# A graph-attention layer on one core: the third bias as a row spread by a product, products that keep TensorE busy, moments in SBUF under one logarithm, and a new order around the scores

## The chip, the cores and the metric

The kernel runs on one core of one Trainium2 chip, in one launch, all in float32 but for the bias rows. The metric is the device time of the run in microseconds (us), the median of three runs.

## The reference, cut to what matters

`x` is (8, 2048, 128) and `adj` (8, 2048, 2048), of which only the 64x64 blocks on the diagonal are used. Per batch entry and block of k = 64 rows:

```python
Wh = h @ W
e = leaky(squeeze(Whc @ a, -1), 0.2)
scores = softmax(blocks * e[..., :, None], axis=-1)
out = einsum('bcij,bcjf->bcif', scores, Whc)
y = leaky(out @ W1 + b1, 0.01)
y = leaky(y @ W2 + b2, 0.01)
y = y @ W3 + b3
z = y + out
z = (z - mean(z)) / sqrt(var(z) + 1e-5) * ln_g + ln_b     # first norm
x = layernorm(x + z)                                       # second norm, no weights
```

## The kernel before

**Tiling.** The 16,384 rows are cut into 32 groups of 512, each four tiles of 128 rows. Every load (`xt`, `xe`, `adj`) and every result (`o`) has a ring of eight buffers; scores, probabilities and small statistics have two; the PSUM tiles `z_ps` of 512 columns have three. `at` and `xe` hold a group as two halves of 64 partitions, so each comes by two DMAs.

**One group, from stage to stage.** DVE takes e = x·(W a) per row (`e_sums`, L289), where `wa_ps` holds W a in every partition. ACT applies the leaky slope (`leaky_e`, L489). POOL multiplies the adjacency by it (`scores`, L223), DVE takes row maxima (`maxima`, L298), POOL subtracts them (`shifted_scores`, L229), ACT takes exponentials (`exponentials`, L483), DVE sums and inverts (`exp_sums` L304, `inverses` L310), POOL multiplies (`probabilities`, L216). PE turns the result (`turn`, L604), ACT copies it (`prob_copy`, L496), PE multiplies by x (`attend`, L614), ACT copies that (`sx_copy`, L504). Then PE does `layer_1` (L621), ACT `hidden_1` (L509), PE `layer_2` (L626), ACT `hidden_2` (L515). The sum z is built in `z_ps` by three sorts of product: a bias product of ones with `b3_rows` (L631), `z_of_sx` (L633) and `z_of_y2` (L639). The weights `Wc`, `W3c` and the bias have their row means taken out, so z has mean zero and its variance is the mean of its squares (`squares`, L523, on ACT).

**The two norms.** The variance of the first norm of group g and that of the second norm of group g-1 are worked on as a pair. ACT takes a logarithm of each (`first_log` L530, `second_log` L535) and then one exponential of minus half of both (`root`, L543). DVE corrects the result in three small steps (`newton_1` L333, `newton_2` L340, `newton_3` L347). DVE copies the first variance into PSUM (L316) and adds epsilon to the second (L321) ahead of that. Then DVE does `scaled_z` (L361), `r_sum` (L372), which adds `u` = x + b (`residual`, L235, on POOL), `statistics` (L379), `mean_variance` (L386) and `mean_times_rstd` (L353). POOL writes three tiles of the output and ACT the fourth (`normalised`, L243 and L550).

**What sets the order.** Nothing plans it: each engine has its own list, written out by hand, and runs it in that order; waits on counting semaphores join the lists. After a start written out call by call, a loop over n repeats, in which each engine works on other groups. ACT's body for n is: `hidden_2(n-1)`, `normalised(n-4)`, `sx_copy(n)`, `exponentials(n+2)`, `leaky_e(n+3)`, `squares(n-1)`, `hidden_1(n)`, `prob_copy(n+1)`, the two logarithms, `root(n-1)`. PE's is `z_of_sx(n)` with the bias product in front, `layer_2(n)`, `attend(n+1)`, `z_of_y2(n)`, `layer_1(n+1)`, `turn(n+2)`. The loads are issued by SP in the order of the groups, seven to eight groups ahead, and the stores too; the weights and the second half of the first `xe` are issued by ACT.

**The start.** PE turns W (L589), builds W a (L592) and W W1 (L594), and runs products of ones that nothing reads (`keep_busy`, L598). ACT takes the mean out of b3, which is loaded spread over all partitions (`third_bias`, L474 to L478), and of W3 (`third_weights`, L466 to L470). DVE splits the bias into three bf16 parts (L391 to L394) and copies three rows of them (L397 to L399).

## Time and profile before

| | |
|---|---|
| median of three runs | 190.47 us (190.04 to 191.26) |
| the profiled execution | 190.18 us, with a span of 188.4 us |
| PE (matmul) busy | 168.9 us, 90% of the span, 1009 instructions |
| PE weight load busy | 127.0 us, 67% |
| DVE busy | 163.2 us, 87%, 1007 instructions |
| ACT busy | 161.4 us, 86%, 619 instructions |
| POOL busy | 139.7 us, 74%, 236 instructions |
| moved by DMA | 30.12 MB, mean 160 GB/s |

The busy times count instructions of an engine that overlap only once. Four engines are between 74% and 90% busy, so a share says little here. In the steady part PE is written as busy all the time and DVE and ACT for 97% of it. A row of the timeline reads: start in us, duration in us, engine, line of the kernel, operation, what it writes and reads, the count, and in brackets how long the engine sat idle before it and which instruction ended that. Two rows of one engine whose starts are closer than the first one's duration show instructions that overlap in its pipeline, so the distance of the starts is what an instruction costs its engine, and the duration is what the next engine waits for.

### The profile page before, as it was taken

The page shows a single profiled execution, that of the slowest core. Times are in us where ns is not written, and L with a number is a line of the kernel's source. Part 1 is how long each engine was busy: PE and PEld are TensorE (multiplying, and loading weights), DVE is VectorE, ACT ScalarE, POOL GpSimd, SP SyncE. Part 2 cuts the span into 40 slices and gives each one's busy share as a digit, 9 for nine tenths or more (in the row PEclk, how much of TensorE's full clock was granted, in tenths as well). Part 3 has the DMA queues.
Part 4 walks back from the last instruction along what each step waited for, and adds up shares of the span by engine and source line. Part 5 has one row for each costly group of instructions (what it writes and reads, how often), then busy time and mean ns, then how long its engine had stood idle before and what let it go on. Part 6 is the DMA issues. An engine that isn't in the chain of part 4 may idle for free. (4 is left out here: it accounts for less than half of the span.)

```text
span 188.4 us, 4529 instructions
## 1 busy us (share of the span) xinstructions
PE 168.9 (90%) x1009; PEld 127.0 (67%) x1009; DVE 163.2 (87%) x1007; ACT 161.4 (86%) x619; POOL 139.7 (74%) x236
## 2 busy tenths in 40 slices
PE   2859899999999999999999999999999999999400
PEld 1345677778777777777877777877777777777200
DVE  1485479999999999999999999999999999877780
ACT  2355799999999999999999999999999999988621
POOL 4233566688888888888988888888888888984633
PEclk9978999999999999999999999999999999999955
DMA  4889996778777657667665666676735111131113
GB/s 109 217 199 213 207 221 174 187 221 217 210 214 196 193 158 208 188 165 192 169 171 168 189 189 186 197 195 186 207 117 167 56 56 36 37 100 61 56 56 111
DMA packets 70075, 30.12 MB, mean 160 GB/s; under 512 B 20000, under 2 KB 70048, under 8 KB 70048
## 3 DMA queue, kind: packets, MB, share of 16 engines
q1 hardware_dynamic: 68480, 29.31, 59.3%
q10 hardware_dynamic: 1568, 0.53, 1.2%
q8 instruction: 8, 0.13, 0.3%
q14 instruction: 19, 0.16, 0.3%
HBM read 21.43 MB, written 8.39 MB: 158 GB/s over the span
## 5 line engine op out<-in xcount | busy, mean ns | idle before, releaser
L243 POOL TENSOR_SCALAR o<-r,rstd,nmr 128x128 f32<-128x128 f32 x96 | 41.9, 452 | 7.8 <-DVE nmr L353 7.7
L614 PEld LDWEIGHTS sx_ps<-pT,x 128*128 128x128 f32 x256 | 34.2, 195 | 15.9 <-issue 15.8
L235 POOL TENSOR_TENSOR u<-x,b_bc 128x512 f32<-128x512 f32 x32 | 40.8, 1276 | 0.0
L229 POOL TENSOR_TENSOR score<-score,smax 128x256 f32<-128x256 f32 x32 | 19.6, 612 | 25.8 <-DVE smax L298 25.8
L639 PE MATMUL z_ps<-W3c,y 128*128 128x128 f32 x256 | 37.0, 288 | 1.7 <-ACT y L515 1.7
L361 DVE SCALAR_TENSOR_TENSOR z_ps<-z_ps,rstd,g_bc 128x128 f32<-128x128 f32 x128 | 36.2, 351 | 0.2
L523 ACT ACTIVATE sq_junk<-z_ps 128x128 f32<-128x128 f32 x128 | 33.6, 276 | 1.9 <-PE z_ps L639 1.6
L614 PE MATMUL sx_ps<-pT,x 128*128 128x128 f32 x256 | 34.7, 280 | 0.5 <-ACT pT L496 0.5
L639 PEld LDWEIGHTS z_ps<-W3c,y 128*128 128x128 f32 x256 | 31.0, 191 | 6.1 <-ACT y L515 1.8
L633 PEld LDWEIGHTS z_ps<-Wc,sx 128*128 128x128 f32 x256 | 33.6, 192 | 1.5 <-issue 0.3
L289 DVE CUSTOM_DVE_ANT_0 e_junk<-xe,own_ps 128x128 f32<-128x128 f32 x128 | 32.9, 280 | 1.1 <-DMA xe<-in_x 1.1
L633 PE MATMUL z_ps<-Wc,sx 128*128 128x128 f32 x256 | 33.7, 275 | 0.0
L626 PE MATMUL y_ps<-y,W_sb 128*128 128x512 f32 x64 | 33.0, 597 | 0.0
L621 PE MATMUL y_ps<-sx,WW 128*128 128x512 f32 x64 | 32.8, 595 | 0.0
L379 DVE BATCH_NORM_STATS2 stats<-r 128x6 f32<-128x128 f32 x128 | 27.6, 278 | 0.0
L523 ACT ACTIVATION_READ_ACCUMULATOR sq_junk<-z_ps 128x1 f32 x128 | 26.4, 207 | 0.0
L223 POOL TENSOR_TENSOR score<-adj,e_lk 128x256 f32<-128x256 f32 x32 | 19.7, 615 | 6.8 <-DMA adj<-in_adj 4.7
L496 ACT ACTIVATE pT<-pt_ps 64x256 f32<-64x256 f32 x64 | 24.2, 378 | 0.5 <-PE pt_ps L604 0.2
L372 DVE TENSOR_TENSOR r<-z_ps,u 128x256 f32<-128x256 f32 x64 | 23.9, 415 | 0.0
L216 POOL TENSOR_TENSOR prob<-prob,probinv 128x256 f32<-128x256 f32 x32 | 19.7, 616 | 4.8 <-DVE probinv L310 4.8
L515 ACT ACTIVATE y<-y_ps,b_sb 128x512 f32<-128x512 f32 x32 | 22.0, 687 | 1.5 <-PE y_ps L626 0.6
L509 ACT ACTIVATE y<-y_ps,b_sb 128x512 f32<-128x512 f32 x32 | 22.5, 703 | 0.7 <-PE y_ps L621 0.7
(65 smaller groups left out, 238.7 us busy)
## 6 DMA issues: line engine op xcount, KB each, us to landing
x<-in_x SPq DMA_DIRECT2D x32, 256.0 KB, 3.2
out<-o SPq DMA_DIRECT2D x32, 256.0 KB, 3.2
xe<-in_x SPq DMA_DIRECT2D x63, 128.0 KB, 3.4
adj<-in_adj SPq DMA_DIRECT2D x64, 64.0 KB, 2.9
W_sb<-in_L_gnn_W ACTq DMA_DIRECT2D x3, 64.0 KB, 3.2
xe<-in_x ACTq DMA_DIRECT2D x1, 128.0 KB, 3.0
W_sb<-in_L_gnn_W SPq DMA_DIRECT2D x1, 64.0 KB, 1.9
b_bc<-in_L_gnn_b ACTq DMA_DIRECT2D x1, 64.0 KB, 4.2
```

The costliest lines, as they stand in the source:

```text
L235: pool.tensor_tensor(u[g % 4][:, :, :], xt[g % RING][:, :, :], each_tile(b_bc), ALU.add).then_inc(u_made, 1)
L243: last = pool.tensor_scalar(o[g % RING][:, s, :], r[g % RING][:, s, :], rstd[(g + 1) % RING][:, 1, s:s + 1], nmr[g % RING][:, s:s + 1], op ...
L289: tile = V.tensor_tensor_reduce(out=e_junk[:, s, :], in0=xe[g % RING][:, s, :], in1=wa_ps, scale=1.0, scalar=0.0, op0=ALU.mult, op1=ALU.ad ...
L361: last = V.scalar_tensor_tensor(z_ps[g % 3][:, s, :], z_ps[g % 3][:, s, :], rstd[g % RING][:, 0, s:s + 1], g_bc[:, :], op0=ALU.mult, op1=A ...
L379: last = V.bn_stats(stats[g % 2][:, s, :], r[g % RING][:, s, :])
L496: last = S.activation(pT[g % 2][half, :, k, :].rearrange("p (t h) i -> p t h i", h=2), pt_ps[half, 0:2 * P].rearrange("p (h t i) -> p t h ...
L523: last = S.activation(sq_junk[:, s, :], z_ps[g % 3][:, s, :], ACT.Square, scale=F ** -0.5, accum_out=var1[g % 2][:, s:s + 1])
L614: last = T.matmul(sx_ps[:, s * P:(s + 1) * P], xt[g % RING][:, s, :], pT[g % 2][:, s, :, :].rearrange("p t i -> p (t i)"), start=True, sto ...
L621: T.matmul(y1_ps[:, :], WW1[:, :], sx[g % 2][:, :], start=True, stop=True).then_inc(l1_done, 1)
L626: T.matmul(y2_ps[:, :], W2_sb[:, :], y1[g % 2][:, :], start=True, stop=True).then_inc(l2_done, 1)
L633: T.matmul(z_ps[g % 3][:, s, :], sx[g % 2][:, s * P:(s + 1) * P], Wc[:, :], start=False, stop=False)
L639: last = T.matmul(z_ps[g % 3][:, s, :], y2[g % 2][:, s * P:(s + 1) * P], W3c[:, :], start=False, stop=s == TG - 1)
```

## The change

`b3` is loaded as one row and spread over the partitions by a product on PE (`b3_ps`), together with W W1, and the centred bias and its remainders lie in PSUM. ACT's part of it waits for both products. DVE takes the bias apart ahead of the exponential sums of group 0 and copies the three rows ahead of the maxima of group 1. `keep_busy` is called from the start, and with other counts. The second half of the first adjacency load is issued by ACT behind its half of `xe`; W2, b1 and b2 are issued behind the first exponential, ln_b and ln_g behind the first `prob_copy`. On ACT `hidden_1(0)` stands ahead of `leaky_e(2)` and `hidden_2(0)` ahead of `leaky_e(3)`; the sequence that the loop repeats is the same but for the logarithms.

The mean squares and the means and variances go into an SBUF tile `moments`, [128, 2, 4, 2]. One logarithm with epsilon as its bias reads both variances of a pair; one DVE copy brings the 16 columns to PSUM, where the three correcting steps and `mean_times_rstd` read them. On DVE that copy stands behind `exp_sums`, and `newton_1` and `newton_2` each one place of `e_sums` later. On POOL `normalised(n-4)` comes behind `scores(n+3)`. On PE the bias product of group n+1 comes between `attend(n+1)` and `z_of_y2(n)`.

```diff
--- before.py
+++ after.py
...
@@ -102,6 +102,10 @@
         own_ps = ps("own_ps", [P, 512])
         wa_ps = own_ps[:, 0:F]
+
+
+        WW1_ps, b3_ps = y2_ps[:, 0:F], y2_ps[:, F:2 * F]
+        b3c_ps, b3_rest, b3_rest2 = (y1_ps[:, F * i:F * (i + 1)] for i in range(3))
         small = lambda at, n: [own_ps[:, at + n * i:at + n * (i + 1)] for i in range(2)]
         stat_ps = small(144, 4 * TG)
         half_ps = small(176, 2 * TG)
...
@@ -161,18 +164,21 @@
         @block.sync
         def _(sync):
+            def halves_of(g):
+
+                return range(2 if g else 1)
+
             def load_xe(g):
                 if real(g):
                     wait(sync, e_summed, g - RING)
-
-                    for t in range(2 if g else 1):
+                    for t in halves_of(g):
                         sync.dma_start(xe[g % RING][BLK * t:BLK * t + BLK, :, :],
                                        half_rows_of(g, t)).then_inc(xe_loaded[g % RING], 16)
             def load_adj(g):
                 if real(g):
                     wait(sync, scaled, g - RING)
-                    for t in range(2):
+                    for t in halves_of(g):
                         sync.dma_start(at[g % RING][BLK * t:BLK * t + BLK, :, :],
                                        blocks_of(g, t)).then_inc(adj_loaded[g % RING], 16)
...
@@ -252,8 +259,8 @@
             scores(3)
             shifted_scores(3)
             for n in range(1, LAST):
+                scores(n + 3)
                 normalised(n - 4)
-                scores(n + 3)
                 shifted_scores(n + 3)
                 if n == 1:
                     pool.wait_ge(b_loaded, 32)
...
@@ -310,16 +317,12 @@
                     V.reciprocal(pinv[g % 2][:, :], psum_[g % 2][:, :]).then_inc(inv_made, 1)
-            def first_variance(g):
-                if real(g):
-                    wait(dve, var1_made, g)
-                    V.tensor_copy(stat(g, 1)[:, 0, :], var1[g % 2][:, :]).then_inc(var1_copied, 1)
-
-            def second_variance(g):
-                if real(g):
-                    wait(dve, mv_made, g, 2)
-                    V.tensor_scalar(var2[g % 2][:, :], stat(g + 1, 1)[:, 1, :], EPS, None,
-                                    op0=ALU.add).then_inc(var2_made, 1)
+            def moments_copy(g):
+                if real(g) or real(g - 1):
+                    wait(dve, var1_made, min(g, GROUPS - 1))
+                    wait(dve, mv_made, g - 1, 2)
+                    V.tensor_copy(stat_ps[g % 2], moments[g % 2][:, :, :, :].rearrange("p k s j -> p (k s j)")
+                                  ).then_inc(moments_copied, 1)
             def norms(g):
                 return slice(0 if real(g) else 1, 2 if real(g - 1) else 1)
...
@@ -383,19 +385,21 @@
                 if real(g):
                     wait_half(dve, stats_made, g, half)
                     for s in range(2 * half, 2 * half + 2):
-                        last = V.bn_aggr(stat_ps[(g + 1) % 2][:, 2 * (TG + s):2 * (TG + s) + 2], stats[g % 2][:, s, :])
+                        last = V.bn_aggr(moments[(g + 1) % 2][:, 1, s, :], stats[g % 2][:, s, :])
                     last.then_inc(mv_made, 1)
-            def third_bias_parts():
+            def third_bias_high():
                 dve.wait_ge(b3c_made, 1)
-                then(V.tensor_copy(b3_hi[:, :], b3c[:, :]))
-                then(V.tensor_tensor(b3_rest[:, :], b3c[:, :], b3_hi[:, :], ALU.subtract))
-                then(V.tensor_copy(b3_mid[:, :], b3_rest[:, :]))
-                then(V.tensor_tensor(b3_rest2[:, :], b3_rest[:, :], b3_mid[:, :], ALU.subtract))
+                then(V.tensor_copy(b3_hi[:, :], b3c_ps))
+                then(V.tensor_tensor(b3_rest, b3c_ps, b3_hi[:, :], ALU.subtract))
+
+            def third_bias_low():
+                then(V.tensor_copy(b3_mid[:, :], b3_rest))
+                then(V.tensor_tensor(b3_rest2, b3_rest, b3_mid[:, :], ALU.subtract))
             def third_bias_rows():
-                V.tensor_copy(b3_rows[0:1, :], b3_hi[0:1, :]).then_inc(b3_made, 1)
-                V.tensor_copy(b3_rows[32:33, :], b3_mid[32:33, :]).then_inc(b3_made, 1)
+                V.tensor_copy(b3_rows[0:1, :], b3c_ps[0:1, :]).then_inc(b3_made, 1)
+                V.tensor_copy(b3_rows[32:33, :], b3_rest[32:33, :]).then_inc(b3_made, 1)
                 V.tensor_copy(b3_rows[64:65, :], b3_rest2[64:65, :]).then_inc(b3_made, 1)
             def e_half(g, half):
@@ -406,13 +410,14 @@
             e_half(0, 1)
             centre(0, W_sb, Wc, Wc_made)
             maxima(0)
+            third_bias_high()
+            third_bias_low()
             exp_sums(0)
             inverses(0)
             e_half(1, 0)
             e_half(1, 1)
-            third_bias_parts()
+            third_bias_rows()
             maxima(1)
-            third_bias_rows()
             e_half(2, 0)
             exp_sums(1)
             inverses(1)
@@ -426,15 +431,14 @@
             e_half(4, 0)
             e_half(4, 1)
             for n in range(1, LAST):
-                first_variance(n - 1)
-                second_variance(n - 2)
                 maxima(n + 3)
                 exp_sums(n + 2)
-                newton_1(n - 1)
+                moments_copy(n - 1)
                 e_sums(n + 4, 0)
                 inverses(n + 2)
+                newton_1(n - 1)
+                e_sums(n + 4, 1)
                 newton_2(n - 1)
-                e_sums(n + 4, 1)
                 e_sums(n + 4, 2)
                 newton_3(n - 1)
                 e_sums(n + 4, 3)
@@ -455,12 +459,12 @@
             S = nc.scalar
             act.dma_start(a_sb[:, :], a[:, :]).then_inc(wa_loaded, 16)
             act.dma_start(xe[0][BLK:P, 0:TG, :], half_rows_of(0, 1)).then_inc(xe_loaded[0], 16)
+            act.dma_start(at[0][BLK:P, :, :], blocks_of(0, 1)).then_inc(adj_loaded[0], 16)
+            act.preload_act_table_set("natural_log_exp_and_others")
+            act.dma_start(b3_row[:, :], b3.rearrange("(o f) -> o f", o=1)).then_inc(b3_loaded, 16)
             act.dma_start(W1_sb[:, :], W1[:, :]).then_inc(w1_loaded, 16)
-            act.preload_act_table_set("natural_log_exp_and_others")
-            act.dma_start(b3_bc[:, :], everywhere(b3)).then_inc(b3_loaded, 16)
-            for dst, src in ((W3_sb, W3), (W2_sb, W2), (b1_sb, column(b1)), (b2_sb, column(b2))):
-                act.dma_start(dst[:, :], src[:, :]).then_inc(w_loaded, 16)
-            act.wait_ge(const_made, 8)
+            act.dma_start(W3_sb[:, :], W3[:, :]).then_inc(w_loaded, 16)
+            act.wait_ge(const_made, 10)
             def third_weights():
                 S.activation(W3_copy[:, :], W3_sb[:, :], ACT.Identity, accum_out=W3_sum[:, 0:1]).then_inc(W3_summed, 1)
@@ -470,12 +474,12 @@
                 S.activation(W3c[:, :], W3_copy[:, :], ACT.Identity, bias=W3_sum[:, 1:2]).then_inc(W3c_made, 1)
             def third_bias():
-                act.wait_ge(b3_loaded, 16)
-                S.activation(b3_copy[:, :], b3_bc[:, :], ACT.Identity, accum_out=b3_sum[:, 0:1]).then_inc(b3_summed, 1)
+                act.wait_ge(ww1_done, 1)
+                S.activation(b3_copy[:, :], b3_ps, ACT.Identity, accum_out=b3_sum[:, 0:1]).then_inc(b3_summed, 1)
                 act.wait_ge(b3_summed, 1)
                 S.activation(b3_sum[:, 1:2], b3_sum[:, 0:1], ACT.Copy, scale=-1.0 / F).then_inc(b3_mean_made, 1)
                 act.wait_ge(b3_mean_made, 1)
-                S.activation(b3c[:, :], b3_copy[:, :], ACT.Identity, bias=b3_sum[:, 1:2]).then_inc(b3c_made, 1)
+                S.activation(b3c_ps, b3_copy[:, :], ACT.Identity, bias=b3_sum[:, 1:2]).then_inc(b3c_made, 1)
             def exponentials(g):
                 if real(g):
@@ -518,27 +522,23 @@
             def squares(g):
                 if real(g):
                     wait(act, z_done, g)
-                    wait(act, var1_copied, g - 2)
+                    wait(act, moments_copied, g - 2)
                     for s in range(TG):
                         last = S.activation(sq_junk[:, s, :], z_ps[g % 3][:, s, :], ACT.Square, scale=F ** -0.5,
-                                            accum_out=var1[g % 2][:, s:s + 1])
+                                            accum_out=moments[g % 2][:, 0, s, 1:2])
                     last.then_inc(var1_made, 1)
-            def first_log(g):
-                if real(g):
-                    wait(act, var1_made, g)
-                    S.activation(lnv[g % 2][:, 0, :], var1[g % 2][:, :], ACT.Ln, bias=eps[:, 0:1]).then_inc(ln1_made, 1)
-
-            def second_log(g):
-                if real(g):
-                    wait(act, var2_made, g)
-                    S.activation(lnv[(g + 1) % 2][:, 1, :], var2[g % 2][:, :], ACT.Ln).then_inc(ln2_made, 1)
+            def logs(g):
+                if real(g) or real(g - 1):
+                    k = slice(0 if real(g) else 1, 2 if real(g - 1) else 1)
+                    wait(act, var1_made, min(g, GROUPS - 1))
+                    wait(act, mv_made, g - 1, 2)
+                    S.activation(lnv[g % 2][:, k, :], moments[g % 2][:, k, :, 1], ACT.Ln, bias=eps[:, 0:1]).then_inc(ln_made, 1)
             def root(g):
                 if real(g) or real(g - 1):
                     k = slice(0 if real(g) else 1, 2 if real(g - 1) else 1)
-                    wait(act, ln1_made, min(g, GROUPS - 1))
-                    wait(act, ln2_made, g - 1)
+                    wait(act, ln_made, g)
                     wait(act, rstd_made, g - 2)
                     S.activation(y0[g % 2][:, k, :], lnv[g % 2][:, k, :], ACT.Exp, scale=-0.5).then_inc(y0_made, 1)
@@ -552,24 +552,25 @@
             leaky_e(0)
             third_bias()
+            S.activation(WW1[:, :], WW1_ps, ACT.Copy).then_inc(ww1_made, 1)
             exponentials(0)
-            act.wait_ge(ww1_done, 1)
-            S.activation(WW1[:, :], y2_ps[:, 0:F], ACT.Copy).then_inc(ww1_made, 1)
+            for dst, src in ((W2_sb, W2), (b1_sb, column(b1)), (b2_sb, column(b2))):
+                act.dma_start(dst[:, :], src[:, :]).then_inc(w_loaded, 16)
+            leaky_e(1)
+            prob_copy(0)
             for dst, src in ((b_bc, ln_b), (g_bc, ln_g)):
                 act.dma_start(dst[:, :], everywhere(src)).then_inc(b_loaded, 16)
-            leaky_e(1)
-            prob_copy(0)
-            act.wait_ge(w_loaded, 16 * 4)
-            third_weights()
             exponentials(1)
             sx_copy(0)
+            act.wait_ge(w_loaded, 16 * 4)
+            hidden_1(0)
             leaky_e(2)
-            hidden_1(0)
             prob_copy(1)
+            third_weights()
             exponentials(2)
+            hidden_2(0)
             leaky_e(3)
             for n in range(1, LAST):
-                hidden_2(n - 1)
                 normalised(n - 4)
                 sx_copy(n)
                 exponentials(n + 2)
@@ -577,25 +578,31 @@
                 squares(n - 1)
                 hidden_1(n)
                 prob_copy(n + 1)
-                first_log(n - 1)
-                second_log(n - 2)
+                logs(n - 1)
                 root(n - 1)
+                hidden_2(n)
         @block.tensor
         def _(pe):
             T = nc.tensor
+
+            def keep_busy(products):
+                for _ in range(products):
+                    T.matmul(z_ps[2][:, :, :], ones[:, :], each_tile(ones), start=True, stop=True)
+
             pe.wait_ge(const_made, 4)
+            keep_busy(3)
             pe.wait_ge(wa_loaded, 32)
             T.transpose(sx_ps[:, 0:P], W_sb[:, :], ident[:, :]).then_inc(W_turned, 1)
+            keep_busy(1)
             pe.wait_ge(a_wide_made, 1)
             pe.wait_ge(WT_made, 1)
             T.matmul(wa_ps, a_wide[:, :], WT[:, :], start=True, stop=True).then_inc(wa_done, 1)
+            keep_busy(1)
+            pe.wait_ge(b3_loaded, 16)
+            T.matmul(b3_ps, ones_f[0:1, :], b3_row[0:1, :], start=True, stop=True)
             pe.wait_ge(w1_loaded, 16)
-            T.matmul(y2_ps[:, 0:F], WT[:, :], W1_sb[:, :], start=True, stop=True).then_inc(ww1_done, 1)
-
-            def keep_busy(products):
-                for _ in range(products):
-                    T.matmul(z_ps[2][:, :, :], ones[:, :], each_tile(ones), start=True, stop=True)
+            T.matmul(WW1_ps, WT[:, :], W1_sb[:, :], start=True, stop=True).then_inc(ww1_done, 1)
             def turn(g):
                 if real(g):
@@ -625,10 +632,13 @@
                     wait(pe, y1_made, g)
                     T.matmul(y2_ps[:, :], W2_sb[:, :], y1[g % 2][:, :], start=True, stop=True).then_inc(l2_done, 1)
-            def z_of_sx(g):
+            def bias_3(g):
                 if real(g):
                     wait(pe, r_made, g - 3, 2)
                     T.matmul(z_ps[g % 3][:, :, :], ones[:, :], each_tile(b3_rows), start=True, stop=False)
+
+            def z_of_sx(g):
+                if real(g):
                     for s in range(TG):
                         T.matmul(z_ps[g % 3][:, s, :], sx[g % 2][:, s * P:(s + 1) * P], Wc[:, :], start=False, stop=False)
@@ -640,19 +650,21 @@
                                         start=False, stop=s == TG - 1)
                     last.then_inc(z_done, 1)
-            keep_busy(8)
+            keep_busy(16)
             turn(0)
-            keep_busy(2)
+            keep_busy(3)
             attend(0)
-            keep_busy(2)
+            keep_busy(3)
             pe.wait_ge(ww1_made, 1)
+            pe.wait_ge(b3_made, 3)
             layer_1(0)
             turn(1)
             pe.wait_ge(Wc_made, 1)
-            pe.wait_ge(b3_made, 3)
+            bias_3(0)
             z_of_sx(0)
             layer_2(0)
             attend(1)
+            bias_3(1)
             pe.wait_ge(W3c_made, 1)
             z_of_y2(0)
             layer_1(1)
@@ -661,6 +673,7 @@
                 z_of_sx(n)
                 layer_2(n)
                 attend(n + 1)
+                bias_3(n + 1)
                 z_of_y2(n)
                 layer_1(n + 1)
                 turn(n + 2)
```

## Rows read from the trace of the kernel before

**Rows 1.** Timeline, ACT, one steady period: start us, duration us, engine, line, operation, count

```profile
147.20 0.28 ACT L523 ACTIVATE sq_junk<-z_ps 128x128 f32<-128x128 f32 x1
...
148.21 0.71 ACT L509 ACTIVATE y<-y_ps,b_sb 128x512 f32<-128x512 f32 x1
...
149.58 0.30 ACT L530 ACTIVATE lnv<-var,eps 128x4 f32<-128x4 f32 x1
...
149.78 0.19 ACT L535 ACTIVATE lnv<-var 128x4 f32<-128x4 f32 x1
...
150.05 0.21 ACT L543 ACTIVATE y<-lnv 128x8 f32<-128x8 f32 x1
...
150.28 0.69 ACT L515 ACTIVATE y<-y_ps,b_sb 128x512 f32<-128x512 f32 x1
```

**Rows 2.** Timeline, PE, the same period

```profile
146.00 1.16 PE L639 MATMUL z_ps<-W3c,y 128*128 128x128 f32 x8
147.00 1.02 PE L621 MATMUL y_ps<-sx,WW 128*128 128x512 f32 x2
...
148.08 0.38 PE L631 MATMUL z_ps<-b_rows,ones 128*128 128x512 bf16 x1
148.29 1.05 PE L633 MATMUL z_ps<-Wc,sx 128*128 128x128 f32 x8
149.19 1.02 PE L626 MATMUL y_ps<-y,W_sb 128*128 128x512 f32 x2
150.05 1.05 PE L614 MATMUL sx_ps<-pT,x 128*128 128x128 f32 x8
151.02 1.16 PE L639 MATMUL z_ps<-W3c,y 128*128 128x128 f32 x8
```

**Rows 3.** Timeline, ACT, the first iteration, where only one logarithm is taken

```profile
24.14 0.30 ACT L530 ACTIVATE lnv<-var,eps 128x4 f32<-128x4 f32 x1
24.47 0.21 ACT L543 ACTIVATE y<-lnv 128x4 f32<-128x4 f32 x1
```

**Rows 4.** Timeline, DVE and POOL, around DVE's small steps

```profile
29.74 0.17 DVE L333 SCALAR_TENSOR_TENSOR own_ps<-own_ps,y 128x8 f32<-128x8 f32 x1 [0.20 <-ACT y L543]
...
163.63 1.28 POOL L235 TENSOR_TENSOR u<-x,b_bc 128x512 f32<-128x512 f32 x1
163.78 0.13 DVE L316 COPY own_ps<-var 128x4 f32<-128x4 f32 x1
...
163.99 0.41 DVE L304 TENSOR_REDUCE probsum<-prob 128x4 f32<-128x256 f32 x1
```

**Rows 5.** Waits, 26 to 170 us: who waited for whom, us in total, times, longest

```profile
POOL score L229 <- DVE smax L298: 22.4, 27, 2.1
```

**Rows 6.** Timeline, all engines, the start

```profile
5.76 3.14 PE L598 MATMUL z_ps<-ones 128*128 128x512 bf16 x8
...
7.39 0.61 POOL L223 TENSOR_TENSOR score<-adj,e_lk 128x256 f32<-128x256 f32 x1 [4.67 <-DMA adj<-in_adj]
...
10.98 0.22 DVE L391 CAST b_hi<-b3c 128x128 bf16<-128x128 f32 x1
...
12.40 2.04 PE L614 MATMUL sx_ps<-pT,x 128*128 128x128 f32 x8 [0.45 <-ACT pT L496]
...
12.50 0.42 DVE L298 TENSOR_REDUCE smax<-score 128x4 f32<-128x256 f32 x1
...
15.42 0.21 ACT L489 ACTIVATE e_lk<-e_x 128x4 f32<-128x4 f32 x1 [0.34 <-DVE e_x L289]
...
16.36 0.69 ACT L509 ACTIVATE y<-y_ps,b_sb 128x512 f32<-128x512 f32 x1 [0.73 <-PE y_ps L621]
...
21.37 0.42 ACT L483 ACTIVATE prob<-score 128x256 f32<-128x256 f32 x1 [0.73 <-POOL score L229]
...
21.78 0.26 ACT L523 ACTIVATE sq_junk<-z_ps 128x128 f32<-128x128 f32 x1
```

**Rows 7.** Timeline, ACT, the last logarithm

```profile
182.90 0.20 ACT L535 ACTIVATE lnv<-var 128x4 f32<-128x4 f32 x1 [3.42 <-DVE var L321]
```

More of the change, by code:

```diff
@@ L56, in program @@
         a_sb, b1_sb, b2_sb = (sb(f"{n}_sb", [P, 1]) for n in ("a", "b1", "b2"))
-        g_bc, b_bc, b3_bc = (sb(f"{n}_bc", [P, F]) for n in ("g", "b", "b3"))
+        g_bc, b_bc = (sb(f"{n}_bc", [P, F]) for n in ("g", "b"))
+        b3_row = sb("b3_row", [1, F])
         WT, WW1 = sb("WT", [P, F]), sb("WW1", [P, F])
         a_wide = sb("a_wide", [P, P])
-        Wc, W3c, b3c = sb("Wc", [P, F]), sb("W3c", [P, F]), sb("b3c", [P, F])
+        Wc, W3c = sb("Wc", [P, F]), sb("W3c", [P, F])
         wmean = sb("wmean", [P, 4])
@@ L88, in program @@
         sq_junk = sb("sq_junk", [P, TG, F])
-        var1 = [sb(f"var1_{i}", [P, TG]) for i in range(2)]
-        var2 = [sb(f"var2_{i}", [P, TG]) for i in range(2)]
+        moments = [sb(f"moments{i}", [P, 2, TG, 2]) for i in range(2)]
         lnv, y0 = ([sb(f"{n}{i}", [P, 2, TG]) for i in range(2)] for n in ("lnv", "y0_"))
@@ L210, in _ @@
             for i in range(2):
+                pool.memset(moments[i][:, :, :, :], 0.0).then_inc(const_made, 1)
                 pool.memset(pT[i][:, :, :, :], 0.0).then_inc(const_made, 1)
@@ L330, in newton_1 @@
                     wait(dve, y0_made, g)
-                    wait(dve, var1_copied, min(g, GROUPS - 1))
-                    wait(dve, mv_made, g - 1, 2)
+                    wait(dve, moments_copied, g)
                     V.scalar_tensor_tensor(pair(half_ps[g % 2])[:, k, :], stat(g, 1)[:, k, :], EPS,
```

6 lines of the change are left out of this document (2 added, 4 removed).

## The prediction

> **What bounds the kernel now.** I read the table of busy times first and it settles nothing: four engines are 74% to 90% busy. The timeline of a steady period says more. The product that finishes z starts at 146.00 and again at 151.02 [rows 2], so a group costs 5.02 us, and from the first squares at 21.78 [rows 6] to those at 147.20 [rows 1] there are 25 periods of 5.017. What sets it? On ACT, `hidden_2` at 150.28 follows `root` at 150.05 by 0.23, and `root` has waited for the second logarithm, 149.78 + 0.19 = 149.97. No step of ACT's list is left that waits for much else. On PE, the z product starts 0.05 after `hidden_2` ended (150.28 + 0.69 = 150.97) [rows 1, 2]: PE, though shown busy without a break, is held there. Two more signs of it: the eight products of L614 have 0.97 until the next, those of L633, of the same size, 0.90; and the eight of L639, which start when their input comes, need 1.00 [rows 2]. So PE could go round in 5.02 - 0.07 - 0.10 = 4.85. DVE waits for `root` too, 0.20 of idle at 29.74 [rows 4], and can do 4.82. POOL stands still 22.4 us over 27 periods, 0.83 in each, for DVE's maxima [rows 5], so 4.2. ACT's list is the bound, with PE 0.17 and DVE 0.20 behind.
>
> **The change, part by part.**
>
> *One logarithm.* Now from the first logarithm to `root` 150.05 - 149.58 = 0.47 pass. In the first iteration, where only one is taken, with the same epsilon as its bias, it is 24.47 - 24.14 = 0.33 [rows 1, 3]. Eight columns in place of four cost nothing I can see (`root` takes 0.21 with either). The saving is 0.14 per group on ACT: 4.88. From below: if only the distance of the two logarithms went, 0.20, and the wait for a longer one came back with its 0.11 of extra duration, it would be 0.09, or 4.93. From above: 0.17, where PE's 4.85 stops it. I take the first iteration's rows, since they are the very sequence that the change leaves. The Trainium skill prices it otherwise: by "ScalarE: Activation LUTs", section "What ACT_TABLE_LOAD costs", an immediate bias costs 186 ns plus 0.833 ns per element, a pointer bias 93 ns more, and neighbours overlap by 93 ns. The durations agree (0.19 without the pointer, 0.30 with it); by it the logarithm that goes, which is the cheap one, is worth 0.10, an estimate from that page that would make the sum below 1.2 us smaller.
>
> *DVE.* L316 and L321 go, 163.99 - 163.78 = 0.21, one copy of 0.13 comes [rows 4]: 4.82 becomes 4.74, not the bound. `newton_1` stands later and finds `root` done; its 0.20 of waiting is used by other work. If that cover is gone it costs 0.2 of DVE, which has 0.14 to spare. `mean_variance` writes to SBUF where it wrote to PSUM: no row; between a few hundredths less and more, I take 0.
>
> *PE.* The bias product costs 0.21 (148.29 - 148.08) wherever it stands [rows 2]. Between `attend` and `z_of_y2` it fills the time in which PE waits for `hidden_2`: from L626 on, PE has 0.86 + 0.90 + 0.21 = 1.97 of products, and y2 is ready after 1.02 + 0.07 + 0.69 + 0.05 = 1.83 [rows 1, 2]. Its wait for r is for a group one nearer, which DVE finishes more than 2 us earlier: 0. The loop through both engines is then squares to `hidden_1` 1.01, on to L626 0.76, products 1.97, z 1.05 + 0.04: 4.83, and 4.94 if L626 also has to load its weights late (0.11, as L639 does now). So the period lies between 4.88 and 4.94, and since the two engines are so near each other I take 4.89.
>
> *POOL.* `normalised` behind `scores` fills the 0.83 of idleness; `shifted_scores` still waits for DVE. Output comes 0.6 later per group, inside a ring of eight: 0. If that cover went, POOL would still have 0.6.
>
> *The sum of the loop.* Of the 30 periods from the squares of group 0 to those of group 30 the first has no second logarithm already. 29 x 0.13 = 3.8 us.
>
> *The start.* The chain that ends it is that of the scores: ACT's exponential of group 3 waits 0.73 for POOL at 21.37, and the first squares follow at 21.78. Adjacency comes earlier: POOL waited 4.67 for it until 7.39 [rows 6], and the second half of it is now issued beside the first instead of behind it, worth up to 1. But ACT's part of the bias now waits for W1, which is issued behind more loads than before and which I expect at 6.7, and DVE's splitting of the bias comes behind it and ahead of the first exponential sums. I take these to cancel. Then the splitting no longer stands ahead of the maxima of group 1; it took DVE from 10.98 to 12.50, and 0.4 of that was delay for the maxima. The three row copies take part of that place, about 0.5. With a warm clock the first `attend` takes 1.05 where it took 2.04 [rows 2, 6], so `hidden_1(0)` can run at about 15.4 where it ran at 16.36. It now stands ahead of `leaky_e(2)`, which ran at 15.42: that goes to 15.4 and most of the 0.69 of `hidden_1`, say 16.0, and the scores of group 2 with it. Half of this is absorbed, since the exponential of group 2 waited for `prob_copy(1)`. `hidden_2(0)` ahead is free, as the loop waits for scores and not for y2. In all the start is 0.3 longer. Bounds: 0.6 shorter if W1 lands early, 3.0 longer by the rival below.
>
> *The end.* The last logarithm waits for L321 at 182.90 [rows 7], which goes; before that one pair passes both logarithms. About 0.25 shorter, bound 0.1 to 0.4.
>
> *Other edits.* Two more memsets of POOL end before DVE's first input has landed; the moved loads of W2, b1 and b2 have over 4 us until `hidden_1(0)`: 0 both.
>
> **The sum.** 190.18 (the execution that the rows are from; span 188.4 and 1.8 around it) - 3.8 + 0.3 - 0.25 = 186.4. That execution is 0.3 below the median of 190.47, so against the median 186.7, 2% faster.
>
> **The rivals.**
>
> *The products that keep PE busy get in the way.* Eight of them took 3.14 us, 0.39 each, against 0.21 for a product of the same columns in steady state [rows 2, 6]: they ran mostly at 1.2 GHz, not 2.4, though the clock column says full. Sixteen now stand ahead of `turn(0)`, which stands 1.4 ahead of the `attend` at 12.40 [rows 6], so near 11.0, and they start near 7.1, behind W1. At 2.4 GHz they end at 10.5, at 1.2 GHz near 13.9, half and half 12.2. For it: the first `attend`, which came behind 2 us of idle PE, ran at half speed (2.04 for 1.05). Against it: products now start at 1.6 and leave fewer gaps. It costs 1.2 to 3.0 and gives 187.9 to 189.7. By the Trainium skill, "TensorE: Matmul & The Clock Gate", Part 1, the array starts slow and sustained activity releases it, which speaks for slow first products.
>
> *PE and ACT hold each other.* L626 exposed each time, a period of 4.94: 29 x 0.08 = 2.3 in place of 3.8, 188.2.
>
> *PE is the bound already.* It is shown busy without a break, and if the 0.97 of L614 and the 1.00 of L639 were its own cost, nothing would come of the logarithm: 190.47 + 0.3 - 0.25 = 190.5. Against it stands that L639 starts exactly 0.05 behind its input.
>
> *Slower: DVE's copy waits for POOL.* The new copy stands about 0.66 behind the start of the maxima, where POOL runs `shifted_scores` and then `residual` without a gap; the old one mostly ran in POOL's idle time. If it has to wait for POOL's running instruction, about 0.44, DVE needs 4.74 + 0.44 = 5.18 per group: 30 x 0.16 = 4.8 slower, near 195. The point from which it decides is a wait of 0.14 against the new period and of 0.28 against the old. The Trainium skill, "GPSIMD Engine Reference", section 1, has POOL's SBUF interface shared with DVE instructions in a two-port mode. Against it: at 163.78 the old copy, of the same kind from SBUF to PSUM, ran in 0.13 beside `residual` that had begun at 163.63 [rows 4].
>
> **How the numbers follow.** A difference under 1% can't be told from none here, so faster is below 188.6 and slower above 192.4. The forecast has 0.53 (its own range 185.4 to 187.6), a start better than bounded 0.04, the busy products 0.14, the mutual hold 0.11, PE as the bound 0.12, DVE's copy or some other wait on DVE 0.06. Faster: 0.53 + 0.04 + half of 0.14 + 0.09 = 0.73. Slower: 0.06. The rest, 0.21, is the same. The range 185.2 to 189.8 leaves out PE as the bound, the copy, and a little below.
>
> **What would show it.** Right: the distance from logarithm to `root` 0.33, a period of 4.88 to 4.90, squares of group 0 near 22.1, the bias product leading straight into `z_of_y2`, POOL waiting in front of `shifted_scores` behind `normalised`. Wrong: a period still at 5.02, or one below 4.85, which PE's sum forbids; `turn(0)` behind 11.5 with products ahead of it; a DVE copy of more than 0.2.

## The result, and the profile after

The changed kernel takes 189.31 us in the median (187.44 to 190.53), the kernel before in the same session 190.41: a ratio of 0.9926, 95% interval 0.9904 to 0.9947. That is 0.7% faster, where 2% was forecast. The interval lies clear of 1, but the gain is under the 1% that the prediction counts as no difference. The time is inside the stated range. The profiled execution took 188.86 us with a span of 187.1, against 190.18 and 188.4.

Three stretches account for the 1.3 us of span. From the start to the first squares 23.36 us passed, where it was 21.78 [rows 6]: 1.58 more. The 30 periods from there to the squares of group 30 took 147.93 where they took 150.52: 2.59 less, a period of 4.93. From there to the end 15.8 for 16.1: 0.3 less.

A steady period of ACT and PE in the changed kernel (timeline; start us, duration us, engine, line, operation, count):

```profile
141.71 0.28 ACT L527 ACTIVATE sq_junk<-z_ps 128x128 f32<-128x128 f32 x1
...
142.72 0.70 ACT L513 ACTIVATE y<-y_ps,b_sb 128x512 f32<-128x512 f32 x1
...
144.08 0.30 ACT L536 ACTIVATE lnv<-moments,eps 128x8 f32<-128x8 f32 x1
...
144.41 0.21 ACT L543 ACTIVATE y<-lnv 128x8 f32<-128x8 f32 x1
...
144.65 0.69 ACT L519 ACTIVATE y<-y_ps,b_sb 128x512 f32<-128x512 f32 x1
```

```profile
140.40 0.38 PE L638 MATMUL z_ps<-b_rows,ones 128*128 128x512 bf16 x1
...
140.61 1.05 PE L649 MATMUL z_ps<-W3c,y 128*128 128x128 f32 x8
...
143.48 1.12 PE L633 MATMUL y_ps<-y,W_sb 128*128 128x512 f32 x2
...
144.44 1.05 PE L621 MATMUL sx_ps<-pT,x 128*128 128x128 f32 x8
...
145.33 0.38 PE L638 MATMUL z_ps<-b_rows,ones 128*128 128x512 bf16 x1
```

The logarithm is 0.33 ahead of `root`, as in [rows 3] and not 0.47 as in [rows 1]. But the place where PE waits has moved. `z_of_y2` (L649) follows the bias product without a gap now and takes 1.05, its weights loaded in time (1.16 in [rows 2]). `layer_2` (L633) takes 1.12 instead of 1.02: it starts 0.06 behind the end of `hidden_1` (142.72 + 0.70 = 143.42) and loads its weights only then (the row of the weight load stands at 143.47, where those of the products around it start at least 0.11 ahead of the product). The next period's bias product comes 4.93 after this one's.

The waits of the changed kernel over its whole span (who waited for whom, us in total, times, longest):

```profile
POOL score L230 <- ACT e_lk L493: 19.9, 31, 3.4
...
POOL score L236 <- DVE smax L305: 9.5, 32, 1.5
DVE own_ps L335 <- ACT y L543: 9.1, 33, 1.1
```

POOL's idle time of [rows 5] is now spread over two waits; it is idle time of an engine that no step of the loops below waits for. DVE still waits for `root` in front of `newton_1`, 33 times, 0.18 in the steady period.

The start of the changed kernel (timeline, all engines):

```profile
6.73 0.80 PE L605 MATMUL y_ps<-W_sb,WT 128*128 128x128 f32 x2
...
7.32 5.00 PE L591 MATMUL z_ps<-ones 128*128 128x512 bf16 x16
...
9.92 0.42 DVE L311 TENSOR_REDUCE probsum<-prob 128x4 f32<-128x256 f32 x1
...
10.63 0.61 POOL L223 TENSOR_TENSOR prob<-prob,probinv 128x256 f32<-128x256 f32 x1 [2.62 <-DVE probinv L317]
...
12.16 0.38 PE L611 MATMUL pt_ps<-ident,prob 128*128 128x128 f32 x2
...
13.49 1.13 PE L621 MATMUL sx_ps<-pT,x 128*128 128x128 f32 x8 [0.30 <-ACT pT L500]
...
16.59 0.69 ACT L513 ACTIVATE y<-y_ps,b_sb 128x512 f32<-128x512 f32 x1 [1.34 <-PE y_ps L628]
...
17.18 0.20 ACT L493 ACTIVATE e_lk<-e_x 128x4 f32<-128x4 f32 x1
...
19.31 0.42 ACT L487 ACTIVATE prob<-score 128x256 f32<-128x256 f32 x1 [0.18 <-POOL score L236]
...
23.36 0.26 ACT L527 ACTIVATE sq_junk<-z_ps 128x128 f32<-128x128 f32 x1
```

The probabilities of group 0 are there at 10.63 + 0.61 = 11.24, but PE turns them at 12.16, behind sixteen products that took 5.00. The first `attend` does run at the full clock (1.13 at a granted clock of 1.00, where it was 2.04 [rows 6] at 0.50). ACT then waits 1.34 for PE in front of `hidden_1(0)`, and `leaky_e(2)` behind it comes at 17.18, 1.76 later than before [rows 6]. The first squares are 1.58 later.

### The profile page after: what moved, and what is told of

It reads as the page before. It is cut to its first block, busy times and chain, and to the rows that moved or that the text cites. A ratio compares the mean times of both kernels' runs of the same rounds, so it can differ in the third digit from the quotient of the medians.

```text
span 187.1 us, 4565 instructions
## 1 busy us (share of the span) xinstructions
PE 170.3 (91%) x1026; PEld 127.1 (68%) x1026; DVE 159.6 (85%) x976; ACT 158.7 (85%) x588; POOL 140.6 (75%) x238
## 4 chain that ended last, share of the span: by engine, by line
PE 73%; POOL 10%; issue 6%; ACT 3%; DVE 3%; DMA 2%; ACTq 1%; POOLq 0%; DVEq 0%
PE y_ps L633 13%; PE sx_ps L621 13%; PE z_ps L649 12%; PE y_ps L628 12%; PE z_ps L643 12%; POOL o L250 5%; POOL u L242 3%; PE pt_ps L611 3%; PE z_ps L638 3%; PE z_ps L591 3%; DMA b_row<-in_L_gnn_b 2%; ACT sq_junk L527 1%; POOL score L236 1%; POOL prob L223 1%; POOL score L230 1%
## 5 line engine op out<-in xcount | busy, mean ns | idle before, releaser
L621 PEld LDWEIGHTS sx_ps<-pT,x 128*128 128x128 f32 x256 | 33.4, 191 | 15.7 <-issue 13.2
L633 PE MATMUL y_ps<-y,W_sb 128*128 128x512 f32 x64 | 35.9, 643 | 1.4 <-ACT y L513 1.3
L649 PEld LDWEIGHTS z_ps<-W3c,y 128*128 128x128 f32 x256 | 32.6, 191 | 4.8 <-ACT y L519 1.6
L649 PE MATMUL z_ps<-W3c,y 128*128 128x128 f32 x256 | 33.9, 276 | 1.6 <-ACT y L519 1.6
L296 DVE CUSTOM_DVE_ANT_0 e_junk<-xe,own_ps 128x128 f32<-128x128 f32 x128 | 34.5, 277 | 1.0 <-PE own_ps L600 1.0
L621 PE MATMUL sx_ps<-pT,x 128*128 128x128 f32 x256 | 33.8, 275 | 0.3 <-ACT pT L500 0.3
L643 PEld LDWEIGHTS z_ps<-Wc,sx 128*128 128x128 f32 x256 | 31.3, 192 | 0.5 <-issue 0.5
```

The lines of the kernel that those rows point to most:

```text
L296: tile = V.tensor_tensor_reduce(out=e_junk[:, s, :], in0=xe[g % RING][:, s, :], in1=wa_ps, scale=1.0, scalar=0.0, op0=ALU.mult, op1=ALU.ad ...
L621: last = T.matmul(sx_ps[:, s * P:(s + 1) * P], xt[g % RING][:, s, :], pT[g % 2][:, s, :, :].rearrange("p t i -> p (t i)"), start=True, sto ...
L633: T.matmul(y2_ps[:, :], W2_sb[:, :], y1[g % 2][:, :], start=True, stop=True).then_inc(l2_done, 1)
L643: T.matmul(z_ps[g % 3][:, s, :], sx[g % 2][:, s * P:(s + 1) * P], Wc[:, :], start=False, stop=False)
L649: last = T.matmul(z_ps[g % 3][:, s, :], y2[g % 2][:, s * P:(s + 1) * P], W3c[:, :], start=False, stop=s == TG - 1)
```

## The experiments

In each, lines are those of the changed kernel. "First squares" is the start of the first `squares` in the profiled execution and the period is taken from steady starts 4.9 to 5.0 apart. Ratios are to the kernel before, run on the same chip, with 95% intervals. A loop here is a chain of steps, through one engine or several, that leads back to its own first step one group later; the period can't be shorter than the sum of its steps.

**The old start under the new loop.** The kernel before with only the loop's edits: `moments`, one logarithm, one copy, POOL's order, and

```diff
                 attend(n + 1)
+                bias_3(n + 1)
                 z_of_y2(n)
```

> The changed kernel's loop (moments, one logarithm, POOL's order, the bias product between attend and z_of_y2) with the start of the kernel before. Theory S: the loop gives 2.6 us and the new start takes 1.6 back, so here the first squares stand at 21.8 us, the period is 4.93, and the time is 190.4 - 2.6 - 0.3 = 187.5, 1.5% under before. Rival: the loop's gain is tied to how it starts (what lies ahead of the first period decides who waits), then the period is not 4.93, or the first squares are late here too.

187.41 us, ratio 0.9841 (0.9808 to 0.9874); period 4.93, first squares 22.3. The loop, with the 0.3 at the end, is worth 1.6% by itself, and its period doesn't depend on the start. The new start gives some of it back: 1.9 us by the medians, 1.1 by the first squares of the two profiled executions (23.36 and 22.27). The first squares stand 0.5 behind those of the kernel before (21.78), where I expected the same; why is open.

**The bias product back in front of z_of_sx.**

```diff
+                bias_3(n)
                 z_of_sx(n)
...
                 attend(n + 1)
-                bias_3(n + 1)
```

> The changed kernel with the bias product of the loop back in front of z_of_sx. Theory H (PE and ACT hold each other): the loop is squares to hidden_1 1.01, on to layer_2 0.76, then 0.96 with its weights loaded late, attend 0.89, bias 0.22, z 1.09, together 4.93; without the bias in it, y2 is waited for instead, 1.12 + 0.04 + 0.74 + 1.20 with 1.77 is 4.87, and ACT's own list of 4.88 sets the period: 4.88, 1.4 us less than the changed kernel, about 187.9. Rival A (ACT alone is the bound at 4.93, its list being longer than was added up): 4.93 as now. Rival P (the product between attend and z is what the loop's gain came from): 4.98 to 5.02, 190.5 or more.

191.05 us, ratio 1.0019 (0.9993 to 1.0044). The period is 4.98, where my theory said 4.88; rival P came true. The timeline of that kernel:

```profile
146.32 1.16 PE L649 MATMUL z_ps<-W3c,y 128*128 128x128 f32 x8
147.31 1.02 PE L628 MATMUL y_ps<-sx,WW 128*128 128x512 f32 x2
...
149.50 1.02 PE L633 MATMUL y_ps<-y,W_sb 128*128 128x512 f32 x2
...
150.22 0.21 ACT L543 ACTIVATE y<-lnv 128x8 f32<-128x8 f32 x1
...
150.56 0.69 ACT L519 ACTIVATE y<-y_ps,b_sb 128x512 f32<-128x512 f32 x1
```

`hidden_2` starts at the very end of `layer_2` (149.50 + 1.02 = 150.52) and 0.34 behind ACT's `root` at 150.22, where 0.23 is what `root` costs [rows 1]. So there is a second loop: from z to `layer_1` 0.99 with z's weights late, from `layer_1` to `layer_2` 2.19, from there to `hidden_2` 1.06, and from `hidden_2` to the next z 0.74: 3.18 + 1.80 = 4.98. Without the bias product's move the one logarithm would have been worth 0.04 per group and not 0.14. The product's move, which I had given no gain of its own, takes 0.21 out of this loop.

**The fourth output tile on POOL.**

```diff
-                    for s in range(TG - 1):
+                    for s in range(TG):
                         last = pool.tensor_scalar(...
...
             for n in range(1, LAST):
-                normalised(n - 4)                 # on ACT
                 sx_copy(n)
```

> The changed kernel with the fourth output tile moved from ACT to POOL, which takes 0.38 per group off ACT and adds 0.43 to POOL. Theory H: the output tile is not in the loop through layer_2, attend, bias and z, so the period stays at 4.93 and ACT stands idle 0.4 in each; the time is that of the changed kernel, within 0.3. Rival A (ACT's list is the bound): the period falls to PE's 4.85, 2.3 us less.

189.72 us, ratio 0.9964 (0.9932 to 0.9997), and a period of 4.93: `root` at 148.85 with the one before at 143.92, and `hidden_1` to `hidden_1` the same (timeline):

```profile
142.22 0.70 ACT L511 ACTIVATE y<-y_ps,b_sb 128x512 f32<-128x512 f32 x1
...
147.15 0.70 ACT L511 ACTIVATE y<-y_ps,b_sb 128x512 f32<-128x512 f32 x1
```

With 0.38 less on ACT nothing is won in the period, and the end, where POOL now writes the fourth tile, is 0.6 longer (16.4 from the squares of group 30, where it was 15.8). ACT's list is not the bound of the changed kernel. What is left at this length is the loop through squares, `hidden_1`, `layer_2`, `attend`, the bias product and z, and PE's own list: in the changed kernel PE goes from product to product without a gap and loses 0.10 only at `layer_2`, whose weights come late (0.96 to `attend`, 144.44 - 143.48, where it is 0.86 in the experiment before).

**Eight products ahead of turn(0).** `keep_busy(16)` becomes `keep_busy(8)`.

> The changed kernel with 8 products ahead of turn(0) in place of 16. Theory: the sixteen took 5.00 us and ended at 12.2, where the probabilities were there at 11.24; with eight, turn(0) starts at 11.3, 0.85 earlier, and the attend of group 0 takes 1.1 if the clock stays at 2.4 GHz or 2.0 if it falls to 1.2 GHz, as it did in the kernel before. So first squares 0.85 earlier at best (22.5, total 188.5) and the same or 0.2 later where the clock falls. Rival: turn(0) is not what the later start hangs on, and the first squares stay at 23.4 though turn(0) is earlier and the clock full.

188.43 us, ratio 0.9895 (0.9866 to 0.9924). `turn(0)` at 11.39, 0.77 earlier, and the `attend` of group 0 at full clock, 1.13; first squares 22.91, 0.45 earlier, half of the 0.85 that I put at best: the three products behind `turn(0)` took 1.24 (0.81 in the changed kernel), so the `attend` came only 0.46 earlier, at 13.03. Four runs lie between 188.37 and 188.55, where the twenty of the changed kernel spread over 3 us; four are too few to say that the spread is smaller.

**leaky_e(2) ahead of hidden_1(0).**

```diff
             sx_copy(0)
+            leaky_e(2)
             act.wait_ge(w_loaded, 16 * 4)
             hidden_1(0)
-            leaky_e(2)
```

> The changed kernel with leaky_e(2) back ahead of hidden_1(0), nothing else. Theory O: hidden_1(0), which waits for PE until 16.6, held leaky_e(2) until 17.18 though its input was there at 15.0; but the exponential of group 2 also stands behind third_weights, a chain of 1.1 us that now starts after hidden_1(0) and ends at 18.95, so of the 2.0 us that leaky_e(2) wins only 0.4 reaches the exponential of group 2 (19.31 now) and the first squares: 23.0 for 23.36, total about 188.9. Rival: the order of leaky_e(2) alone is the whole of the later start, first squares at 21.8.

188.92 us, ratio 0.9921 (0.9880 to 0.9961); first squares 23.46. `leaky_e(2)` ran at 15.63, yet the exponential of group 2 at 19.41, right behind the last step of `third_weights` at 19.11. The order of `leaky_e(2)` alone wins nothing, in this execution not even the expected 0.4: its sixteen products took 5.50 and `turn(0)` came at 12.64.

**The start repaired in three places.**

```diff
-            keep_busy(16)
+            keep_busy(8)
...
             for dst, src in ((W2_sb, W2), (b1_sb, column(b1)), (b2_sb, column(b2))):
                 act.dma_start(dst[:, :], src[:, :]).then_inc(w_loaded, 16)
+            act.wait_ge(w3_loaded, 16)
+            third_weights()
             leaky_e(1)
...
             sx_copy(0)
+            leaky_e(2)
+            act.wait_ge(w_loaded, 16 * 3)
             hidden_1(0)
-            leaky_e(2)
             prob_copy(1)
-            third_weights()
```

> The changed kernel with three things of its start altered: leaky_e(2) ahead of hidden_1(0), third_weights behind the first exponential (ACT is idle there for 2.3 us; W3 gets a semaphore of its own), and 8 products ahead of turn(0). Theory O, both orders together: leaky_e(2) at 15.1, exponential of group 2 at 17.5 for 19.31, first squares at 21.6 for 23.36, the period still 4.93, total 187.4 to 187.7. Rival C (the later start comes from loads and the bias chain up to turn(0), not from ACT's order): first squares not before 22.6, total 188.4.

186.82 us, ratio 0.9819 (0.9789 to 0.9849), first squares 21.84, though W W1 came 0.5 later than in the changed kernel. The exponential of group 2 (19.31 in the changed kernel) now stands at

```profile
17.78 0.42 ACT L487 ACTIVATE prob<-score 128x256 f32<-128x256 f32 x1
```

The two orders on ACT do most of it, as the run with sixteen products below shows; `third_weights` was not moved alone.

**The squares split.**

```diff
-                squares(n - 1)
+                squares(n - 1, range(TG - 1))
                 hidden_1(n)
+                squares(n - 1, range(TG - 1, TG))
```

> The changed kernel, in whose loop ACT does three of the four squares, then hidden_1, then the fourth. This takes 0.25 out of the loop z, squares, hidden_1, layer_2, attend, bias product, z and leaves ACT's list as long. Theory H: the 4.93 is that loop, so the period falls to ACT's own 4.88, 1.4 us less than the changed kernel. Rival (4.93 is a sum of fixed costs of PE that another order on ACT doesn't touch): 4.93. Rival (hidden_1 then waits for layer_1, which ends about 0.1 behind the third square, and that goes into ACT's list): 4.95 or more.

190.37 us, ratio 1.0018 (0.9994 to 1.0042); the period is 4.98, longer by 0.05. The third case came true: `hidden_1` at 150.00 follows the end of `layer_1` (148.94 + 1.02) by 0.04 and everything behind it moves. The loop is `layer_1` 1.06, `hidden_1` 0.59, a square 0.25, `prob_copy` 0.79, logarithm 0.33, `root` 0.23, `hidden_2` 0.74, z 1.00, together 4.99. I had left out that z, waiting for y2, holds `layer_1` by its late weights.

**Repaired start and split squares.** Both edits above.

> The start of e6_start_repaired with the split squares of e7_split. If both theories hold the gains add: first squares at 21.6, a period of 4.88, 190.4 - 0.2 - 29 x 0.14 - 0.3 = 186.0, about 2.3% under the kernel before. If the loop doesn't fall by the split, 187.4 to 187.7.

188.43 us, ratio 0.9898 (0.9873 to 0.9924): first squares 21.66, the loop not shorter: its period is 4.98 again.

**root behind hidden_2, with and without the split.** Both on the repaired start, and

```diff
-                root(n - 1)
                 hidden_2(n)
+                root(n - 1)
```

> The repaired start, the split squares, and root behind hidden_2 in ACT's list. In e7_split the loop was hidden_1 0.59, a square 0.25, prob_copy 0.79, logarithm 0.33, root 0.23, hidden_2 0.74, z 1.00 with its weights late, layer_1 1.06: 4.99, measured 4.98. Taking root out of it leaves 4.76, the loop by the squares is 4.68, PE's own sum 4.85 and DVE's round with a later root 4.87. Theory H (the period is the longest of such loops and can be added up from the rows): 4.87, total 185.2 to 185.6, 2.5% under the kernel before. Rival: a wait that no row shows yet takes over, and the period stays at 4.93 or more.

> The repaired start and root behind hidden_2, the squares left whole. Theory H: ACT's list gets shorter, but the loop z, squares, hidden_1, layer_2, attend, bias product doesn't hold root, so the period stays at 4.93, and the time is that of e6_start_repaired, 186.8. Rival (ACT's list is the bound after all): 4.85 to 4.88, 185.4.

189.50 (0.9943, 0.9919 to 0.9968) and 189.88 us (0.9966, 0.9940 to 0.9991), a period of 4.99 in both. Both numbers of mine were wrong. In the second kernel the logarithm waits for DVE (timeline, ACT):

```profile
149.05 0.30 ACT L536 ACTIVATE lnv<-moments,eps 128x8 f32<-128x8 f32 x1 [0.39 <-DVE moments L388]
...
149.38 0.69 ACT L519 ACTIVATE y<-y_ps,b_sb 128x512 f32<-128x512 f32 x1
...
149.96 0.20 ACT L543 ACTIVATE y<-lnv 128x8 f32<-128x8 f32 x1
```

The round is logarithm 0.33, `hidden_2` 0.58, `root` to DVE 0.24, then DVE from `newton_1` to `mean_variance` and back, the remaining 3.84. I had added this round up to 4.87. From logarithm to `root` it is 0.91 now.

**Sixteen products in the repaired start.** `keep_busy(8)` becomes `keep_busy(16)` again.

> e6_start_repaired with the change's 16 products ahead of turn(0) in place of 8. Theory: turn(0) then starts 0.4 to 0.9 later than the probabilities allow (by when W1 has landed), and of that 0.3 to 0.5 comes through to the first squares, by way of hidden_1(0) and prob_copy(1): first squares near 22.3, total 187.3. Rival: with leaky_e(2) no longer behind hidden_1(0) the scores don't hang on PE at all, and 16 products cost nothing: 186.8.

187.76 us, ratio 0.9846 (0.9803 to 0.9889; four runs from 186.85 to 188.76). `turn(0)` at 12.18 for 11.81, first squares 22.04 for 21.84. By the medians sixteen cost 0.9 more than eight, by this profile 0.2; the four runs don't say which. With sixteen products and both orders the first squares are 1.3 ahead of those of the changed kernel.

**The bias product in two halves.** The repaired start, and

```diff
+                bias_3(n, 1)          # tiles 2 and 3, on top of the bank that half 0 has started
                 z_of_sx(n)
                 layer_2(n)
                 attend(n + 1)
-                bias_3(n + 1)
+                bias_3(n + 1, 0)      # tiles 0 and 1
```

> e6_start_repaired with the bias product cut in two: the half for two tiles of group n+1 stays between attend and z_of_y2 (0.11 in place of 0.22), the other half goes in front of z_of_sx. Two loops bound the period from either side of this product: with all of it between attend and z_of_y2 the one by squares and hidden_1 measured 4.93, with all of it in front of z_of_sx the one by layer_1, z_of_sx, layer_2 and hidden_2 measured 4.98. Theory H: halves give 4.93 - 0.11 = 4.82 and 4.98 - 0.11 = 4.87, so ACT's own list (4.88) sets the period, first squares at 21.8, total 186.8 - 29 x 0.05 = 185.4. Rival: the second product has a fixed cost of its own on PE (0.1 with its weights), PE's sum is then 4.95 and the time that of e6_start_repaired or more, 187.

185.43 us (185.34 to 185.73), ratio 0.9734 (0.9697 to 0.9772): 2.7% faster than the kernel before, the best of all. A period of it, PE and ACT:

```profile
147.10 1.10 PE L651 MATMUL z_ps<-W3c,y 128*128 128x128 f32 x8
...
149.11 0.27 PE L640 MATMUL z_ps<-b_rows,ones 128*128 128x256 bf16 x1
...
150.12 1.02 PE L634 MATMUL y_ps<-y,W_sb 128*128 128x512 f32 x2
```

```profile
146.30 0.69 ACT L519 ACTIVATE y<-y_ps,b_sb 128x512 f32<-128x512 f32 x1
...
149.25 0.71 ACT L513 ACTIVATE y<-y_ps,b_sb 128x512 f32<-128x512 f32 x1
...
150.94 0.21 ACT L543 ACTIVATE y<-lnv 128x8 f32<-128x8 f32 x1
...
151.18 0.69 ACT L519 ACTIVATE y<-y_ps,b_sb 128x512 f32<-128x512 f32 x1
```

`hidden_2` returns after 4.88, `layer_2` takes 1.02 again, and a half product costs PE 0.11 (149.11 to the next at 149.22). ACT's steps have the distances of the kernel before, but for the logarithm: 4.88 is the length of its list, which the prediction had taken for the bound of the change itself. The second loop stands at the same length, as its 4.87 had said: `hidden_2` starts 0.24 behind `root` and 0.04 behind the end of `layer_2` (150.12 + 1.02 = 151.14), and z loads its weights only behind `hidden_2` (147.04, after 146.30 + 0.69 = 146.99). This run doesn't tell which of the two holds. It does rule out that 4.93 was a fixed cost of PE's products, since all of them run here in 4.88.

## Why the prediction was wrong

The forecast for the profiled execution was 186.4 and it took 188.86. Of the 2.4 between them the loop's gain accounts for 1.2 and the start for 1.3. The time lies inside the range only because the range took in the two rivals that came true in part; that is no merit of the sum.

**The bound.** "ACT's list is the bound, with PE 0.17 and DVE 0.20 behind" held for the kernel before and was no guide to the one after. I compared each engine's own sum (4.88, 4.85, 4.74) and one loop through two engines (4.83, or 4.94). The loop `layer_1`, `z_of_sx`, `layer_2`, `hidden_2`, z stood only 0.04 below the old period, at 4.98. Its parts are in [rows 1, 2]: 3.19 from z to `layer_2`, 1.02, 0.74 behind it, 4.95 without the step from `layer_2` to `hidden_2`, which the bias experiment shows to be 0.04. I missed it: of the change's 0.09 per group the logarithm alone gives 0.04, the moved bias product the rest.

**The size of the loop's gain.** Forecast 29 x 0.13 = 3.8, measured 2.6. This is the rival in which PE and ACT hold each other, at 4.94 and 2.3; it got 0.11. The step that failed is the overlap at `layer_2`: the prediction had 4.83 with its weights loaded ahead and 4.94 with them late, and took 4.89 only "since the two engines are so near each other". But y1 is there just too late for the weights to be loaded ahead, in every period, and that 0.1 closes the loop: 1.01 + 0.76 + 0.96 + 0.89 + 0.22 + 1.09 = 4.93. The fourth-tile experiment shows that it isn't ACT's list; the halves show that with a half product less between `attend` and z, and one more ahead of `layer_2`, the weights are in time (1.02) and the period falls to 4.88.

**The start.** Forecast 0.3 longer, measured 1.58, inside the bound of 3.0. Two steps were mis-sized. The sixteen products: 5.00 us for sixteen, ending at 12.2, is my half-and-half case, and `turn(0)` at 12.16 with products ahead of it is the sign of being wrong that I had named. So the timing of this rival (0.14) came true. Its price of 1.2 and more did not: eight in place of sixteen gave back 0.45 of the first squares here, and 0.2 in the repaired start (0.9 by the medians in either case). The order: I had `leaky_e(2)` at 16.0 and "Half of this is absorbed"; it ran at 17.18, and nothing was absorbed, since `third_weights`, which I had not placed, now stood in front of the exponential of group 2. The repaired start moves both and brings the first squares from 23.36 to 21.84. By the profiles 1.3 of the 1.5 are the order's and 0.2 the products'. I can't say it to better than 0.3, since the products and the landing of W1 differ from run to run: sixteen took 4.76 to 6.09 us in six profiled kernels.

**What held, and what did not.** The distance from logarithm to `root`, 0.33. The Trainium skill, "ScalarE: Activation LUTs", section "What ACT_TABLE_LOAD costs", would have made the saving on ACT 0.10; in the kernel with halves ACT goes round in 4.88, so the saving on its list of 5.02 is at least 0.14, and the trace decides for the row. The end, 0.3 for 0.25. DVE's copy was not held: 0.17 at 144.03 while POOL ran `shifted_scores` from 143.87. No run shows a cost of POOL's new order, though none takes it alone. That `newton_1` would find `root` done did not hold: DVE still waits 0.18 there, without cost at this period. The first `attend` ran at full clock.

## What to carry to other kernels

Where several engines are within 4% of one another, add up the loops that cross engines as well as each engine's list, and do it for the order after the change: a wait that goes turns the next loop into the bound, here at 0.04 of a saving of 0.14. An instruction that lengthens one loop at one possible place and another loop at the other can be cut, and its halves shared between them. Put work that only keeps an engine busy where nothing wanted can be behind it, and count what else stands in a list between a moved instruction and the one that was to profit.

## What the runs showed of the hardware

In the changed kernel the first of the sixteen products of 512 bf16 columns started 0.43 apart (7.32, 7.75, 8.18), and the last ones 0.21 apart, both under a granted clock of 1.00 in the profile; 512 columns in 0.43 and in 0.21 us are 1.2 and 2.4 GHz, if a column takes one cycle. So the column reads full there while the products run at half speed. When the change between them comes differs between the profiled executions, and with it the start. The sixteen took 5.00 in the changed kernel, and in the kernel with split squares, whose start is the same code (timeline):

```profile
7.62 6.09 PE L593 MATMUL z_ps<-ones 128*128 128x512 bf16 x16
```

A DVE instruction between two SBUF tiles was held while POOL worked. In the changed kernel the last step of centring W took 0.73 and ended 0.09 behind POOL's instruction; in the kernel before, where POOL is idle at that point, it takes 0.29:

```profile
6.22 0.73 DVE L284 TENSOR_SCALAR Wc<-W_sb,wmean 128x128 f32<-128x128 f32 x1
6.25 0.61 POOL L230 TENSOR_TENSOR score<-adj,e_lk 128x256 f32<-128x256 f32 x1 [3.44 <-ACT e_lk L493]
```

The third row copy of the bias, which reads PSUM since the change, ran in 0.29 beside POOL:

```profile
11.74 0.61 POOL L230 TENSOR_TENSOR score<-adj,e_lk 128x256 f32<-128x256 f32 x1 [0.49 <-ACT e_lk L493]
...
11.90 0.29 DVE L403 CAST b_rows<-y_ps 1x128 bf16<-1x128 f32 x1
```

The Trainium skill, "VectorE: DVE Perf Modes", section "Mode 2×_2P — use both read ports for one tensor", says that a single-source instruction can use both SBUF ports, and not with a PSUM operand; "GPSIMD Engine Reference", section 1, says that POOL shares its SBUF interfaces with DVE and that DVE's two-port modes contend for them. The rows agree with both; which mode an instruction ran in they don't show.

A product whose weights weren't loaded ahead cost PE about 0.11 more (1.12 for 1.02, 1.16 for 1.05). It was paid where the input came last, and the bias product's move took it from z to `layer_2`. Why the logarithm of eight columns keeps ACT for 0.33 even ahead of an instruction that doesn't need it (149.05 to 149.38 above), while the old one let the next start after 0.20 [rows 1], stays open.
